# Two transposes moved from TensorE to DMA in an attention and quantised feed-forward kernel

### Which function is being tuned?

```
# x: (8, 256, 512)   ctx: (8, 256, 128)   32 heads of 16, 8 groups of keys and values
def ffn(x, w_gate, w_up, w_down):              # 512 -> 2048 -> 512
    gate, up = mx_linear(x, w_gate), mx_linear(x, w_up)
    inter = silu(gate) * up                    # "u" in the kernel
    return mx_linear(inter, w_down)            # quantises inter along its last axis

x = x + xattn(layernorm(x), ctx, ctx)          # softmax(q k^T / 4) v
x = x + ffn(layernorm(x), w_gate, w_up, w_down)
```

### What does the change do?

The PE transposes of `uq` and `yq` and ScalarE's copies of them are gone. ScalarE's queue issues a DMA transpose from SBUF to SBUF for each: `uq` to `uT` at the place of the earlier copy, behind the step's second exponential, and `yq` to `hT` right behind that instead of near the end of the step. The down and gate products, and GpSimd's next write of `uq` and `yq`, wait for the transfer. The second half of the bank pair `wabs`, which was `fbank`, becomes a fourth score bank, from the step on in which the weights' quantisation has left it.

```diff
--- before.py
+++ after.py
@@ -154,9 +154,8 @@
         up_ps = ps("up_ps", [P, IB])
         abank = ps("abank", [P, 512])
         wabs = ps("wabs", [P, CH])
-        down_ps, fbank = wabs[:, 0:E], wabs[:, 512:1024]
+        down_ps = wabs[:, 0:E]
         abank_bf = abank[:, :].bitcast(BF16)
-        fbank_bf = fbank.bitcast(BF16)
         wbank = [gate_ps[:, :].bitcast(BF16), up_ps[:, :].bitcast(BF16)]
 
 
@@ -243,7 +242,6 @@
         out_done = sem("out_done")
         out_stored = sem("out_stored")
         abank_read = sem("abank_read")
-        fbank_read = sem("fbank_read")
         w_loaded = [sem(f"w_loaded{i}") for i in range(3)]
 
         weights = (w_gate, w_up, w_down)
@@ -302,26 +300,25 @@
 
 
 
-        s_bank, s_before, in_bank = {}, {}, {}
+        s_bank, s_before, in_bank, turn = {}, {}, {}, 0
+        s_banks = [scores_ps[i][:, :] for i in range(3)] + [wabs[:, 512:1024]]
         for s in range(FIRST, LAST):
             for n in range(4):
                 for kind, g in (("exp", stage(s, LAG_EXP)), ("max", stage(s, 0))):
                     if g is not None:
                         unit = (kind, 4 * g + n)
-                        i = len(s_bank) % len(scores_ps)
-                        s_bank[unit], s_before[unit], in_bank[i] = scores_ps[i], in_bank.get(i), unit
-
-
-
-        a_order, f_order = [], []
+                        i = turn % (4 if s > W_STEPS[-1] + 1 else 3)
+                        s_bank[unit], s_before[unit], in_bank[i] = s_banks[i], in_bank.get(i), unit
+                        turn = i + 1
+
+
+
+        a_order = []
         for s in range(FIRST, LAST):
             extra = extra_uses(s)
             a_order += [extra[0], ("pv", stage(s, LAG_PV)), extra[1]]
-            f_order += [("u", stage(s, LAG_DOWN)), ("h", tile(s, LAG_HT))]
         a_order = [use for use in a_order if use and use[1] is not None]
-        f_order = [use for use in f_order if use[1] is not None]
         a_read = {use: n + 1 for n, use in enumerate(a_order)}
-        f_read = {use: n + 1 for n, use in enumerate(f_order)}
 
         block = stack.enter_context(nc.Block())
 
@@ -443,12 +440,12 @@
                 v = stage(s, LAG_FFN + 1)
                 if v is not None:
                     pool.wait_ge(u8c_done, v + 1)
-                    pool.wait_ge(u_transposed, v)
+                    pool.wait_ge(u_transposed, 16 * v)
                     gp.tensor_tensor(blocks(uq), blocks(u8c), spread(u_exp[v % 2][:, :]), ALU.mult).then_inc(uq_done, 1)
                 t = tile(s, LAG_LN2 + 1)
                 if t is not None:
                     pool.wait_ge(y8c_done, t + 1)
-                    pool.wait_ge(h_transposed, t)
+                    pool.wait_ge(h_transposed, 16 * t)
                     gp.tensor_tensor(blocks(yq), blocks(y8c), spread(y_exp[:, :]), ALU.mult).then_inc(yq_done, 1)
                 b = early(s, LAG_STATS)
                 if b is not None:
@@ -550,10 +547,16 @@
                 exps(s, 1)
                 v = stage(s, LAG_DOWN)
                 if v is not None:
-                    act.wait_ge(u_transposed, v + 1)
+                    act.wait_ge(uq_done, v + 1)
                     if v >= 2:
                         act.wait_ge(down_done, v - 1)
-                    sc.activation(uT[:, v % 2].rearrange("p c i -> p (c i)"), fbank_bf[:, 0:IB], ACT.Copy).then_inc(fbank_read, 1)
+                    act.dma_start_transpose(uT[:, v % 2], uq).then_inc(u_transposed, 16)
+                t = tile(s, LAG_HT)
+                if t is not None:
+                    act.wait_ge(yq_done, t + 1)
+                    if t >= 2:
+                        act.wait_ge(up_ready, NB * (t - 1))
+                    act.dma_start_transpose(hT[:, t % 2], yq).then_inc(h_transposed, 16)
                 q_term(uses[0], 1)
                 exps(s, 2)
                 q_term(uses[0], 2)
@@ -574,12 +577,6 @@
                     act.wait_ge(l2_shift, t + 1)
                     act.wait_ge(y8_done, t)
                     sc.activation(y, xr[:, t // NC, t % NC], ACT.Identity, bias=shift2[:, :], scale=rstd2[:, :]).then_inc(l2_done, 1)
-                t = tile(s, LAG_HT)
-                if t is not None:
-                    act.wait_ge(h_transposed, t + 1)
-                    if t >= 2:
-                        act.wait_ge(up_ready, NB * (t - 1))
-                    sc.activation(hT[:, t % 2].rearrange("p c i -> p (c i)"), fbank_bf[:, 0:E], ACT.Copy).then_inc(fbank_read, 1)
                 exps(s, 3)
                 if in_q(uses):
                     attended(s)
@@ -786,6 +783,11 @@
             pe.wait_ge(id_one, 1)
             pe.wait_ge(idf_one, 1)
 
+            def first_use(s):
+
+                if s > W_STEPS[-1] + 1:
+                    pe.wait_ge(w_rounded, NCHUNK)
+
             def max_scores(s, n):
                 g = stage(s, 0)
                 if g is None:
@@ -800,6 +802,8 @@
                     pe.wait_ge(max_done, before + 1)
                 if kind == "exp":
                     pe.wait_ge(exp_done, before + 1)
+                if kind is None:
+                    first_use(s)
                 for j in range(2):
                     last = te.matmul(s_bank["max", 4 * g + n][:, j * S:j * S + S], qT[b % 2][0:KROWS, G * kv + 2 * hp + j, c * P:c * P + P],
                                      kT[b % 3][0:KROWS, kv, :], start=True, stop=True)
@@ -880,7 +886,7 @@
                 vf = stage(s, LAG_FFN)
                 if vf is not None:
                     t, col = vf // NB, vf % NB * IB
-                    pe.wait_ge(fbank_read, f_read["h", t])
+                    pe.wait_ge(h_transposed, 16 * (t + 1))
                     pe.wait_ge(gth_done, vf)
                     for c in range(EC):
                         last = te.matmul(gate_ps[:, :], hT[:, t % 2, c, :], wT[:, 0, c * I + col:c * I + col + IB],
@@ -895,32 +901,18 @@
                         last = te.matmul(up_ps[:, :], hT[:, t % 2, c, :], wT[:, 1, c * I + col:c * I + col + IB],
                                          start=(c == 0), stop=(c == EC - 1))
                     last.then_inc(up_ready, 1)
-                v = stage(s, LAG_DOWN)
-                if v is not None:
-                    pe.wait_ge(uq_done, v + 1)
-                    pe.wait_ge(fbank_read, f_read["u", v] - 1)
-                    for j in range(IB // P):
-                        last = te.transpose(fbank_bf[:, j * P:(j + 1) * P], uq[:, j * P:(j + 1) * P], ident[:, :])
-                    last.then_inc(u_transposed, 1)
                 q_less(uses[0], 0)
                 exp_scores(s, 2)
                 max_scores(s, 2)
                 q_less(uses[0], 1)
                 if not in_q(uses):
                     values(s)
-                t = tile(s, LAG_HT)
-                if t is not None:
-                    pe.wait_ge(yq_done, t + 1)
-                    pe.wait_ge(fbank_read, f_read["h", t] - 1)
-                    for j in range(EC):
-                        last = te.transpose(fbank_bf[:, j * P:j * P + P], yq[:, j * P:j * P + P], ident[:, :])
-                    last.then_inc(h_transposed, 1)
                 exp_scores(s, 3)
                 max_scores(s, 3)
                 v = stage(s, LAG_DOWN)
                 if v is not None:
                     blk = v % NB
-                    pe.wait_ge(fbank_read, f_read["u", v])
+                    pe.wait_ge(u_transposed, 16 * (v + 1))
                     if blk == 0:
                         pe.wait_ge(out_done, v // NB)
                     for j in range(IB // P):
```

### Where does the old version spend its time?

The page is one execution under the profiler, slowest core; times in us unless marked ns, Lnnn a source line. Parts: engine busy times, 40 slices in busy tenths (PEclk is TensorE's granted clock), DMA queues, the critical chain, the costliest instruction groups (busy, mean ns, idle before and its releaser), DMA issues.

```text
span 601.8 us, 10466 instructions
## 1 busy us (share of the span) xinstructions
PE 471.8 (78%) x3344; PEld 238.5 (40%) x3344; DVE 516.4 (86%) x1016; ACT 359.5 (60%) x644; POOL 323.7 (54%) x365
## 2 busy tenths in 40 slices
PE   0426465477887789898998999899989999986874
PEld 0223233233433345454544545454544544442331
DVE  5997999998847599989989998999999886788684
ACT  7645443468758557766875676566565667652332
POOL 5784666555513065536545653654555375566564
PEclk9999999998869999999999999999999999999899
DMA  6396997523851915476184509236350000000000
GB/s 225 136 177 175 200 177 190 131 78 55 122 60 32 153 22 74 46 127 76 34 84 108 55 17 147 48 28 60 38 74 19 2 22 19 2 19 17 17 3 35
DMA packets 61877, 46.68 MB, mean 78 GB/s; under 512 B 3712, under 2 KB 52608, under 8 KB 61824
## 3 DMA queue, kind: packets, MB, share of 16 engines
q1 hardware_dynamic: 53264, 32.12, 35.4%
q10 hardware_dynamic: 8560, 13.90, 8.3%
HBM read 33.55 MB, written 12.06 MB: 76 GB/s over the span
## 4 chain that ended last, share of the span: by engine, by line
PE 39%; DVE 21%; issue 13%; POOL 9%; ACT 8%; DMA 5%; ACTq 2%; SPq 2%; POOLq 0%; DVEq 0%
PE abank L872 7%; DVE nm L631 7%; PE wabs L928 6%; PE gate_ps L886 6%; PE scores L804 5%; PE scores L822 5%; PE up_ps L895 5%; DMA kT<-q_scratch 3%; DVE wmax L607 3%; DVE ffn L685 3%; ACTq L522 2%; ACT pt L488 2%; DVE ffn L677 2%; POOL ffn L406 2%; ACT qTs L499 2%
## 5 line engine op out<-in xcount | busy, mean ns | idle before, releaser
L631 DVE TENSOR_REDUCE nm<-scores 128x2 f32<-128x512 f32 x256 | 172.8, 682 | 36.3 <-PE scores L804 35.3
L488 ACT ACTIVATE pt<-scores 128x512 f32<-128x512 f32 x256 | 150.5, 595 | 40.7 <-PE scores L822 35.6
L406 POOL TENSOR_TENSOR ffn<-ffn,u_inv 128x512 fp8e4<-128x512 f32 x64 | 67.1, 1049 | 136.4 <-DVE u_inv L617 136.4
L804 PE MATMUL scores<-kT,qT 96*128 96x256 bf16 x512 | 110.0, 304 | 30.4 <-ACT pt L488 22.7
L822 PE MATMUL scores<-qT,kT 99*128 99x512 bf16 x256 | 101.9, 398 | 2.8 <-DVE nm L631 2.3
L804 PEld LDWEIGHTS scores<-kT,qT 96*128 96x128 bf16 x512 | 50.3, 107 | 79.6 <-ACT pt L488 37.8
L447 POOL TENSOR_TENSOR ffn<-ffn,u_exp 128x512 bf16<-128x512 fp8e4 x64 | 67.0, 1048 | 25.3 <-DVE ffn L742 25.3
L415 POOL TENSOR_TENSOR ffn<-ffn,wscale 128x1024 bf16<-128x1024 bf16 x24 | 45.7, 1902 | 54.0 <-DVE ffn L691 54.0
L928 PE MATMUL wabs<-wT,ffn 128*128 128x512 bf16 x256 | 66.7, 383 | 10.0 <-ACT ffn L556 8.7
L872 PE MATMUL abank<-pt,va 128*32 128x256 f32 x1024 | 72.8, 404 | 1.4 <-ACT qTs L499 1.0
L895 PE MATMUL up_ps<-wT,ffn 128*128 128x512 bf16 x256 | 67.3, 386 | 5.3 <-DVE ffn L751 5.3
(11 more groups left out here) (80 smaller groups left out, 731.7 us busy)
## 6 DMA issues: line engine op xcount, KB each, us to landing
qT<-q_scratch SPq DMA_DIRECT2D x96, 128.0 KB, 6.0
q_scratch<-qTs SPq DMA_DIRECT2D x8, 960.0 KB, 9.4
xr<-in_x SPq DMA_DIRECT2D x8, 512.0 KB, 8.5
out<-xr SPq DMA_DIRECT2D x16, 256.0 KB, 2.1
xr<-in_L_ffn_w_gate ACTq DMA_DIRECT2D x6, 512.0 KB, 4.4
kT<-q_scratch SPq DMA_DIRECT2D x48, 64.0 KB, 6.6
xr<-in_L_ffn_w_up ACTq DMA_DIRECT2D x5, 512.0 KB, 8.1
xr<-in_L_ffn_w_down ACTq DMA_DIRECT2D x5, 512.0 KB, 5.6
```

What stands on the lines that cost most here:

```text
L406: gp.tensor_tensor(blocks(u8), blocks(u[v % 2]), spread(u_inv[:, :]), ALU.mult, saturate=False).then_inc(u8_done, 1)
L488: sc.activation(pt[g % 2][:, tc, hp * 512:hp * 512 + 512], s_bank["exp", 4 * g + n][:, :], ACT.Exp, scale=float(D) ** -0.5).then_inc(exp_d ...
L631: ve.tensor_reduce(nm[:, b % 2, c, h:h + 2], scores, AX.X, ALU.max, negate=True).then_inc(max_done, 1)
L804: last = te.matmul(s_bank["max", 4 * g + n][:, j * S:j * S + S], qT[b % 2][0:KROWS, G * kv + 2 * hp + j, c * P:c * P + P], kT[b % 3][0:KRO ...
```

### What were the times without the change?

| | |
|---|---|
| time, median of three runs | 602.98 us (602.35 to 604.91) |
| the profiled execution | 603.94 us, span 601.8 us |
| PE / DVE / ACT / POOL busy | 78% / 86% / 60% / 54% of the span |
| granted TensorE clock, mean | 0.975 |
| ACT's tanh reads of the gate bank (L547), three steps | start at 402.27, 409.19 and 415.28 us; 0.60 us each |
| a gate product (L886, four matmuls) | 1.03 us |
| u's transposes (L903) | 256 in 64 steps, 219.3 to 596.6 us of the span |

### What did the forecast say?

PE and DVE were taken to set the pace mid-run, then the feed-forward chain once scores run out. Terms: +44 mid-run, +45 in the last 24 steps, +10 beside loads, sum +99 us, about 700 us, range 625 to 800.

### Faster or slower?

Change in run time: +10.2%.

The changed kernel takes 664.57 us, median of four runs (664.53 to 667.97), against 602.78 us for the kernel before: a ratio of 1.1023, with a 95% interval of 1.0981 to 1.1065. It is 61.8 us slower. Runs more than 1.5% above the fastest of the same kernel are left out of the ratios given here.

What follows compares the result with a forecast made beforehand.

Steps and rivals of the forecast that it cites:

- the larger term: Middle of the run: the loop of 7.6 us against 6.5 adds 1.1 us in some 40 steps, +44 us.
- the smaller one: Where loads of queries and keys fill the DMA engines: transposes landing near 5.4 us add some 10 us.
- a loop of 3.6 us plus a transfer of 4 us: Middle of the run, one down product to the next: 7.6 us against 6.5, +1.1 us in some 40 steps, +44.
- the gain that the prediction had allowed: Middle of the run: DVE loses no work and, at 96% busy, caps the gain at some 0.2 us a step.
- Landings near 5.4 us beside the loads: Where loads of queries and keys fill the DMA engines: such landings of the transpose add some 10 us.
- In the last 24 steps the loop: Steps from about 480 to 597 us: loop of 6.7 us against 4.8 each, so +1.9 us a step, +45.
- The freed bank of PSUM: Fourth score bank: can return part of waits such as the 1.07 us of PE at 407.89.
- the slower case: Whole kernel: the added transfer lengthens the loops, +99 us, about 700 us; chance of slower 0.86.
- TensorE's transposes, 0.39 us of each step: On PE's path: u's four transposes are removed, 0.39 us of each step, and the normed tile's every fourth step.

### Why was the prediction right in direction and range, and wrong in its terms?

**Main cause.** The transposes by DMA share the DMA engines with the loads of queries and keys, which SP issues in bursts of 12 and of 6. With these loads left out the changed kernel took 619.7 us instead of 664.6, and the kernel before 602.6 instead of 603.5. So some 45 of the 62 us are the meeting of the two. Without the loads the two kernels differ by 1.0 us in the mixed stage (the 38 steps with all kinds of work) and by 14.9 us in the tail (the last 25 steps, in which the scores run out). In the mixed stage TensorE stood 41.7 us before the down product for a transpose with the loads and 11.2 us without them, and it was busy for 249.8 us instead of 231.4, at a granted clock of 0.91 instead of 0.99. The trace of the changed kernel shows one meeting, first in the timeline:

```profile
385.75 1.03 PE L920 MATMUL wabs<-wT,ffn 128*128 128x512 bf16 x4
...
389.72 1.21 ACTq L553 DMA_TRANSPOSE ffn<-ffn  x1
...
391.03 1.23 ACTq L559 DMA_TRANSPOSE ffn<-ffn  x1
...
398.96 1.46 PE L920 MATMUL wabs<-wT,ffn 128*128 128x512 bf16 x3 [5.42 <-DMA ffn<-ffn]
```

The DMA page of the same trace from 386 to 391 us, with the queue (q1 is SP's, q10 ScalarE's), its packets, MB and share of the 16 engines' time, and the median landing of the transpose issued there:

```profile
q1 hardware_dynamic: 1114, 0.53, 97.8%
...
ffn<-ffn ACTq DMA_TRANSPOSE x1, 9.2
```

The same from 391 to 394.5 us, with the packets of all queues first:

```profile
DMA packets 741, 0.35 MB, mean 100 GB/s; under 512 B 56, under 2 KB 741, under 8 KB 741
...
q1 hardware_dynamic: 741, 0.35, 130.4%
```

The same from 394.5 to 399.5 us:

```profile
q1 hardware_dynamic: 674, 0.36, 67.5%
q10 hardware_dynamic: 1088, 0.26, 66.8%
```

From 385.84 on SP had issued nine loads when the transpose was issued at 389.72, and three more followed at once. Of the 741 packets from 391 to 394.5 us all are of queue 1: up to 394.5, almost 5 us after the issue, no packet of queue 10 moved. A calm transpose, one with no loads beside it, moves its first packets about 1.2 us after its issue (the one issued at 410.82 from 412.0 on) and has landed after 2.4. In the last window both queues move: the transposes of u and of the normed tile (1088 packets) between the remaining loads and the first stores behind them. The landing came 9.2 us after the issue, and the down product stood 5.42 us for it.

**The forecast: slower, about 700 us, between 625 and 800.** The direction held, and 664.6 us lies in the range; the loss forecast was 97 us, the measured one 62. The terms under it did not hold one by one. That the mixed stage lost 47 us where 44 and 10 were forecast is luck: the larger term was nearly nothing, and the smaller one nearly all of it.

**In the mixed stage, each step is a loop of 3.6 us plus a transfer of 4 us: +1.1 us in some 40 steps, +44.** This step failed: with the loads of queries and keys left out of both kernels, the mixed stage grew by 1.0 us in all. The transfer was over-sized: 2.4 us from issue to landing with no loads beside it. And it starts earlier than the prediction had it: the issue begins 0.07 us after the second exponential begins, since nothing ties it to the exponential's end. A calm step of 5.90 us has 2.80 us from the issue to the down product, with no wait for the transpose, and is 0.2 us shorter than the 6.12 of before. That is the gain that the prediction had allowed from VectorE being busy for 38.3 of 40 us, but over the whole mixed stage nothing of it is left even without the loads (254.5 us against 253.5).

**Landings near 5.4 us beside the loads add some 10.** The mechanism was right, the size was not: some 45 us. Two things were left out. In the meeting shown, the transpose didn't share with the burst from its issue on: its first packet moved almost 5 us after the issue instead of about 1.2, and then its packets went between others; the longest landing of a transpose of u was 9.4 us. Beside a burst of six it was milder: a transpose issued at 426.71 moved its first packets from about 427.9 on and landed after 4.7 us, while its issue held ScalarE's queue for 2.41 us. And after the stall TensorE came back at the lower clock: 5 us of standing were followed by 3 us of work at a granted clock of 0.50, that is 1.2 GHz. The step after this burst of twelve took 8.76 us instead of 6.78; by an estimate from the clock, 3.00 us of work at 0.50 would be 1.5 us at full clock, so most of these 2 us is clock. Nor did it help to hold half of a burst until a transpose had landed (660.0 to 673.2 us in four runs): the held loads then met the next one.

**In the last 24 steps the loop is gate product, tanh, a transfer of 4 us and down product: +1.9 us each, +45.** Right that the transfer enters the loop here, wrong in the links and in its size: the tail grew by 13 to 15 us. The timeline of the tail in the kernel before:

```profile
587.92 1.04 PE L928 MATMUL wabs<-wT,ffn 128*128 128x512 bf16 x4 [0.69 <-ACT ffn L556]
...
588.79 1.03 PE L886 MATMUL gate_ps<-wT,ffn 128*128 128x512 bf16 x4
...
589.66 1.03 PE L895 MATMUL up_ps<-wT,ffn 128*128 128x512 bf16 x4
589.86 0.60 ACT L547 ACTIVATE ffn<-gate_ps 128x512 f32<-128x512 f32 x1 [1.99 <-PE gate_ps L886]
...
590.52 0.39 PE L903 MATMUL wabs<-ident,ffn 128*128 128x128 bf16 x4
590.94 0.60 ACT L556 ACTIVATE ffn<-wabs 128x512 bf16<-128x512 bf16 x1 [0.49 <-PE wabs L903]
...
591.60 1.04 PE L928 MATMUL wabs<-wT,ffn 128*128 128x512 bf16 x4 [0.69 <-ACT ffn L556]
```

And in the changed kernel:

```profile
640.97 1.04 PE L920 MATMUL wabs<-wT,ffn 128*128 128x512 bf16 x4 [1.70 <-DMA ffn<-ffn]
...
641.84 1.03 PE L892 MATMUL gate_ps<-wT,ffn 128*128 128x512 bf16 x4
...
642.91 0.60 ACT L544 ACTIVATE ffn<-gate_ps 128x512 f32<-128x512 f32 x1 [3.87 <-PE gate_ps L892]
642.97 1.23 ACTq L553 DMA_TRANSPOSE ffn<-ffn  x1
...
645.60 0.60 PE L920 MATMUL wabs<-wT,ffn 128*128 128x512 bf16 x2 [1.86 <-DMA ffn<-ffn]
```

Before, transposes, copy and the gaps between them take from 590.52 to 591.60, 1.1 us, and the loop is 3.68 us. After, the issue begins at 642.97, with the tanh and not behind it, and the down product starts at 645.60: 2.6 us, a loop of 4.63. So the transfer is longer than what it replaced by about 1.5 us. The stretch from the down product to it is shorter by 0.6 us (2.00 instead of 2.60): TensorE's transposes stood behind the up product in its order, and the issue stands behind the start of the tanh, which waits for the gate product. So these steps grow by about 1 us instead of 1.9, and the tanh's 0.60 us is no link. With the issue moved ahead of the tanh the tail became 129.2 instead of 134.0 us, and the tanh waited for the issue.

**The freed bank of PSUM, as a fourth score bank, returns part of waits such as one of 1.07 us.** It was given no term in the slower case and was worth the most on the good side: with three banks the changed kernel takes 684.2 us, so the bank returns 19.6 us. In other words the move of the transposes alone costs 684.2 - 603.5 = 80.7 us, and the bank hides a quarter of it. In the mixed stage TensorE waited 12.5 us for banks in the kernel before, 19.2 us in the changed one with three banks, and 0.4 with four. The worth is not that wait alone: with the loads left out the bank was worth 8.9 us, at a wait of 19.6 us with three banks.

**TensorE's transposes, 0.39 us of each step, go off its path.** They are gone, but TensorE's busy time over the span rose by 8.6 us. In the mixed stage it is 249.8 us at a granted clock of 0.91, and with the loads left out 231.4 us at 0.99, so it is the lower clock that goes with the rise.

### What carries over to other kernels?

A transfer that replaces on-chip work must be priced by its landing while the other queues are full, not by its landing on idle queues: here up to 9.4 us instead of 2.4, and that meeting was some 45 of the 62 us lost. Look for the bursts of other queues in the stage where the transfer will stand, and count how long the transfer has between its issue and its reader; a calm step can have room enough and the kernel still lose. Leaving the other traffic out of both kernels separates the meeting from the latency in one pair of runs.

### What did the runs show of the hardware?

- A DMA transpose of 128 x 512 bf16 from SBUF to SBUF held the issuing queue for 1.21 us at the median (at most 2.41) and landed 2.4 us after the issue began, at the median of 64. For comparison, a 16 KB plain transfer in the same queue took 2.1 us. The Trainium skill, VectorE: DVE Perf Modes, section "The three transpose paths", gives 1309 ns for a 128 x 128 transpose by DMA; here four such blocks landed within 2.4 us, so per block the trace shows less.
- An issue in ScalarE's queue overlapped an activation that was running (a tanh from 642.91 to 643.51, the issue from 642.97), but the next activation waited: with the issue ahead of the tanh, the tanh began at 639.76, right after the issue from 638.41 to 639.66, though its operand was ready at 638.65.
- A transpose issued behind a burst of loads in another engine's queue moved no packet for almost 5 us, against about 1.2 us with no loads beside it, and landed after 9.2 us. Why it had to wait before it shared (the order inside the queues, or the engines' outstanding work) was not separated.
